# A head's weights asked for behind the turning of slot 0, and new edges of attention

## The edit

A head's weights from head 3 on wait, beside their buffer, for slot 0's turned probabilities of the head two ahead. At the start of attention the first seven groups go to seven different PSUM banks, and all four key groups come before the rotary and query groups. In the last head the copies and turnings are in another order, a part of the output product stands ahead of the turnings of slots 5 and 6, and the first output weights are asked for at an earlier group.

```diff
@@ -392,11 +392,15 @@
 
         def rotary_group(n):
 
-            return n + 2 if n < 2 else own_groups_done(n - 2) + 2
+            return n + 4 if n < 2 else own_groups_done(n - 2) + 2
 
         def queries_rotated(h, half):
 
             return 8 * (h // 2) + 4 * half + 2 + 2 * (h % 2)
+
+        def group_bank(n):
+
+            return bank(n if n < 5 else 5 + n % 2)
 
         blk = top.enter_context(nc.Block())
 
@@ -774,6 +778,8 @@
             def load_head(h):
                 if h >= 2:
                     gp.wait_ge(pj_mm, own_groups_done(h - 2) + (6 if h == 2 else 0))
+                    if h > 2:
+                        gp.wait_ge(pt_ld[0], 16 * (2 * h - 3))
                 gp.dma_start(out=wh[h % 2][:], in_=wh_t[h]).then_inc(wh_ld[h % 2], 16)
 
             def load_pair(j):
@@ -802,11 +808,13 @@
 
             def take_bank():
 
-                k = g[0] % 2
-                if g[0] >= 2:
-                    pe.wait_ge(pj_cp[k], g[0] // 2)
+                n = g[0]
                 g[0] += 1
-                return bank(5 + k)
+                if n == 5:
+                    pe.wait_ge(q_cp, 24)
+                if n >= 7:
+                    pe.wait_ge(pj_cp[n % 2], n // 2)
+                return group_bank(n)
 
             def copied_out(n):
 
@@ -950,15 +958,12 @@
                     mm.then_inc(sp_mm, 1)
 
             pe.wait_ge(a_trcp, 16)
-            pe.wait_ge(q_cp, 23)
-            project_k(0, 0)
+            for t in range(4):
+                project_k(0, t)
             pe.wait_ge(q_cp, 24)
-            project_k(0, 1)
             project_r(0, 0)
             project_r(0, 1)
             project_q(0, 0)
-            project_k(0, 2)
-            project_k(0, 3)
             project_v(0, 0)
             project_v(0, 1)
             for h in range(H):
@@ -981,8 +986,8 @@
                         project(0, 14, 20)
                         turn_probabilities(1)
                     if not more and p == 5:
+                        project(0, 20, 24)
                         turn_probabilities(2)
-                        project(0, 20, 24)
                     if not more and p == 6:
                         turn_probabilities(3)
                         project(0, 24, 30)
@@ -1016,8 +1021,9 @@
                     if not more and p == 3:
                         copied_out(own_groups_done(h) - 1)
                         project(0, 0, 14)
+            project(1, 0, 4)
             turn_probabilities(6)
-            project(1, 0, 8)
+            project(1, 4, 8)
             turn_probabilities(7)
             values(NSLOT - 4)
             project(1, 8, 16)
@@ -1112,10 +1118,10 @@
 
             def filled():
 
-                k = g[0] % 2
+                n = g[0]
                 g[0] += 1
-                ac.wait_ge(pj_mm, g[0])
-                return bank(5 + k), pj_cp[k]
+                ac.wait_ge(pj_mm, n + 1)
+                return group_bank(n), pj_cp[n % 2]
 
             def keep_r(n):
                 src, done = filled()
@@ -1163,13 +1169,11 @@
                 ac.copy(oT[:, c:c + 512], turn_ps[:, 0:512]).then_inc(ot_cp, 1)
 
             ac.wait_ge(xs_st, 16)
-            keep_k(0, 0)
-            keep_k(0, 1)
+            for t in range(4):
+                keep_k(0, t)
             keep_r(0)
             keep_r(1)
             keep_q(0, 0)
-            keep_k(0, 2)
-            keep_k(0, 3)
             keep_v(0, 0)
             keep_v(0, 1)
             for h in range(H):
@@ -1187,6 +1191,7 @@
                         keep_v(h + 1, 0)
                     if not more and p == 4:
                         copy_probabilities(0)
+                        copy_probabilities(1)
                     if not more and p == 5:
                         copy_probabilities(2)
                     if not more and p == 6:
@@ -1194,8 +1199,6 @@
                     if not more and p == 7:
                         copy_probabilities(5)
                     exponentials(8 * h + p)
-                    if not more and p == 4:
-                        copy_probabilities(1)
                     if not more and p == 6:
                         copy_probabilities(4)
                     if p == 1:
@@ -1291,8 +1294,9 @@
                 gp.dma_start(out=tile[:].rearrange("p (k n) -> p k n", k=n),
                              in_=turned[:, first:first + n, :]).then_inc(xr_ld[k], 16)
 
+            gp.wait_ge(pj_mm, rotary_group(31) + 1)
+            load_outputs(0, 0)
             gp.wait_ge(pj_mm, own_groups_done(30))
-            load_outputs(0, 0)
             load_outputs(0, 1)
             gp.wait_ge(pj_mm, own_groups_done(31))
             gp.wait_ge(pt_ld[0], 16 * (2 * H - 1))
```

## The computation

```python
xn = layernorm(x)
c_q = xn @ w_q_down                      # 1536
c_kv = xn @ w_kv_down                    # 512
k_rope = rope(xn @ w_k_rope)             # 64, one for all heads
q_nope, q_rope = c_q @ w_q_up_nope, rope(c_q @ w_q_up_rope)      # 32 heads, 128 + 64
scores = (q_nope @ w_uk_h) @ c_kv.T + q_rope @ k_rope.T
probs = softmax(causal(scores / sqrt(192)))
out = concat_h((probs @ c_kv) @ w_uv_h.T) @ w_out
g = silu(xn @ (qweight * scales + scaled_zeros).T + bias)
return x + out * g
```

## Where the time went without the edit

| | us |
|---|---|
| median of 3 runs | 2123.03 |
| the 3 runs | 2119.71, 2123.03, 2132.04 |
| the profiled execution's own time | 2134.78 |
| its span (core 2, the slowest) | 2133.2 |
| TensorE busy in it | 2077.3 (97%) |
| VectorE, ScalarE busy | 1070.4 (50%), 707.5 (33%) |

### Profiler output for the unedited kernel

One profiled execution on the slowest core, in us unless ns is written; L12 is line 12 of the kernel. 1 busy time (PEld: TensorE's weight loads), 2 busy tenths in 40 slices (PEclk: granted clock), 3 DMA queues, 4 the chain that ended last, 5 costly groups with the idle time before them and its releaser, 6 DMA issues.

```text
span 2133.2 us, 38271 instructions; the slowest of 8 cores (2111.8 to 2133.2 us)
## 1 busy us (share of the span) xinstructions
PE 2077.3 (97%) x13902; PEld 1152.1 (54%) x13902; DVE 1070.4 (50%) x2230; ACT 707.5 (33%) x1097; POOL 90.7 (4%) x144
## 2 busy tenths in 40 slices
PE   4999999889999999999999999999999999999999
PEld 3787444456666666666666654444444444444444
DVE  5673000546666666666666653334444333444433
ACT  4574101546666666666666630000000000000000
POOL 0000000000000000000000010000000000000000
PEclk9999999989999999999999999999999999999999
DMA  9968851988898878898888899999989999998984
GB/s 242 264 213 188 167 87 32 123 109 133 131 134 131 132 132 132 129 133 134 130 134 125 132 258 227 190 196 187 196 191 196 198 189 184 199 195 192 189 181 107
DMA packets 568916, 348.79 MB, mean 164 GB/s; under 512 B 465312, under 2 KB 501024, under 8 KB 563104
## 3 DMA queue, kind: packets, MB, share of 16 engines
q1 hardware_dynamic: 503888, 224.18, 54.0%
q0 software_dynamic: 46272, 88.61, 26.7%
q10 hardware_dynamic: 18576, 33.56, 4.5%
HBM read 284.87 MB, written 25.17 MB: 145 GB/s over the span
## 4 chain that ended last, share of the span: by engine, by line
PE 95%; DMA 2%; DVE 1%; ACT 1%; issue 1%; SPq 0%; DVEq 0%; ACTq 0%
PE ps_all L1362 21%; PE ps_all L1333 18%; PE ps_all L763 8%; PE ps_all L820 8%; PE ps_all L895 6%; PE ps_all L878 6%; PE ps_all L879 6%; PE ps_all L840 5%; PE ps_all L829 5%; PE ps_all L850 4%; PE ps_ka L700 2%; PE ps_kb L702 2%; PE ps_all L944 2%; PE ps_x L672 1%; DMA PT<-P 1%
## 5 line engine op out<-in xcount | busy, mean ns | idle before, releaser
L1333 PE MATMUL ps_all<-oT,wo_r 128*128 128x512 bf16 x1824 | 403.0, 379 | 0.0
L1073 DVE TENSOR_REDUCE negm<-ps_all 128x1 f32<-128x2048 f32 (+7 forms) x256 | 347.7, 1358 | 91.8 <-PE ps_all L879 77.8
L1150 ACT ACTIVATE P<-ps_all,negm 128x2048 bf16<-128x2048 f32 (+7 forms) x256 | 312.4, 1221 | 167.1 <-DVE negm L1073 148.6
L1406 ACT ACTIVATE g_t<-ps_all,bias 128x512 f32<-128x512 f32 x64 | 44.0, 687 | 780.9 <-PE ps_all L1362 780.8
L1333 PEld LDWEIGHTS ps_all<-oT,wo_r 128*128 128x128 bf16 x1824 | 178.3, 98 | 215.4 <-issue 0.2
L1448 DVE TENSOR_TENSOR g_t<-ps_all,g_t 128x512 f32<-128x512 f32 x63 | 43.6, 692 | 494.9 <-ACT g_t L1406 494.9
L1438 DVE TENSOR_SCALAR w_nat<-q_st,scz 128x128 bf16<-128x128 int32 x1024 | 268.5, 351 | 16.9 <-PE ps_x L931 14.8
L878 PE MATMUL ps_all<-kn,qn 128*128 128x512 bf16 (+1 forms) x640 | 228.9, 358 | 1.3 <-ACT P L1150 1.3
L879 PE MATMUL ps_all<-krT,qr 128*128 128x512 bf16 (+1 forms) x640 | 223.7, 358 | 0.0
L1070 DVE TENSOR_TENSOR ps_all<-ps_all,mask_sb 128x256 f32<-128x256 f32 x256 | 110.5, 432 | 179.3 <-PE ps_all L879 172.6
L895 PE MATMUL ps_all<-v,PT 128*128 128x128 bf16 x2304 | 171.0, 220 | 19.0 <-DMA PT<-P 18.9
(11 more groups left out here) (99 smaller groups left out, 2053.0 us busy)
## 6 DMA issues: line engine op xcount, KB each, us to landing
q_st<-q_t SPq DMA_DIRECT2D x62, 1024.0 KB, 7.8
xa<-x_ln SPq DMA_DIRECT2D x32, 1024.0 KB, 9.6
wo_r<-wout_t POOLq DMA_DIRECT2D x64, 512.0 KB, 7.7
wh<-wh_t POOLq DMA_DIRECT2D x32, 640.0 KB, 8.7
x_t<-x_res ACTq DMA_DIRECT2D x64, 256.0 KB, 4.6
out_own<-x_t ACTq DMA_DIRECT2D x63, 256.0 KB, 4.5
wqd_bf<-wqd_t POOLq DMA_DIRECT2D x12, 1024.0 KB, 10.8
xn_scr<-xnT_own SPq DMA_DIRECT2D x1, 8192.0 KB, 60.9
```

The costliest lines, as they stand in the source:

```text
L1073: ve.tensor_reduce(negm[h % 2][:, p:p + 1], ps_all[:, 512 * fb:512 * fb + 256 * (i + 1)], axis=AX.X, op=ALU.max, negate=True).then_inc(s_m ...
L1150: ac.activation(P[p % 4][:, 0:256 * (i + 1)], ps_all[:, 512 * fb:512 * fb + 256 * (i + 1)], AF.Exp, bias=negm[h % 2][:, p:p + 1], accum_ou ...
L1333: mm = pe.matmul(bank(P_BANKS[u % 6]), wo_r[k][:, (K % 16) * 128:(K % 16) * 128 + 128], oT[:, K * NT + hf * 512:K * NT + hf * 512 + 512], ...
```

## Measured

New time over old: 1.0169, so slower.

The changed kernel is slower: 2165.99 us median of 5 runs against 2122.24 us, ratio 1.0169, 95% interval 1.0137 to 1.0202. In some executions, of both kernels, all cores of one die ran at a lower granted clock and the time was longer, up to 2515.63 us; the ratios here leave them out (three runs of the changed kernel are left), the medians hold them, so the ratios are what is compared.

What follows compares the result with a forecast made beforehand. TensorE was taken to bound the kernel in attention. Without waits for turned probabilities the span is 2114.6 us; less 2.0 and 1.0, plus 1.6 above span, 2113 us; with 1.5 us for remaining delay, 2114.5 us, range 2109 to 2123 us.

Steps and rivals of the forecast that it cites:

- What bounds attention: TensorE, busy 264.89 of the 265 us from 600 to 865 us on core 2; gain only from its remaining waits.
- Asking some microseconds later costs nothing: Attention: delaying a head's weights was priced at nothing, as they are first read in the next head's slot 2.
- The sum: Whole kernel: 2114.6 - 2.0 - 1.0 = 2111.6 us of span, plus 1.6 us profiled time above span, 2113 us; 1.5 us added.
- The strongest other side: Attention: delayed weights hold the turning of slots 1 to 3 on some core; one 17.8 us stall stays, about 2130 us.
- The first gain: Core 2, head 1, slot 0: without 18.9 us of waits for turned probabilities, 17.8 us in one, its span is 2114.3 us.
- The seven banks at the start of attention and the reordered last head: Start of attention: copy waits of 2.1 us vanish, about 2.0 us kept; last head: work put ahead covers perhaps 1 us.

## Review

### Why the prediction was wrong

It forecast 2114.5 us (2109 to 2123) and called a slower kernel unlikely (0.07); the kernel took 2165.99 us, ratio 1.0169. A turning, below, is the DMA transpose of one slot's probabilities, P into PT.

**The main cause: the new wait on slot 0's turned probabilities moves the weight load, from head 3's on, onto slot 2's turning, and in odd heads the rotary weights' load comes right behind it.** Asked for at 5.0 us instead of 1.3 us after slot 0's turning is issued, the up-projection weights land at 11.7 us, and the rotary weights, asked for at 8.6 us as before, at 17.1 us. Slot 2 is turned at 6.6 us and used at 16.2 us, so both loads run through its turning. In odd heads its median rose from 7.4 to 9.7 us and its longest from 12.1 to 18.3 us, against 9.6 us of time; TensorE waited 57 times for slot 2 on the 8 cores (174.7 us), 56 times in odd heads; before, twice (4.6 us). The wait put alone into the kernel before gave 1.0164 (1.0120 to 1.0207), all of the loss, and the change without it 0.9979 (0.9954 to 1.0004). Holding back only the rotary weights until slot 3 had landed cut the waits for slot 2 from 57 to 5 and the ratio to 1.0012 (0.9985 to 1.0040).

**Point by point.**

- *What bounds attention* (TensorE busy 264.89 of 265 us, with few waits): right, but read as if it showed slack. It showed no idle time; it did not show how near the DMA work stood to making some. Slot 2's turning in odd heads already took up to 12.1 us with 9.6 us to go, and 2 waits for it stood in the trace before.
- *"Asking some microseconds later costs nothing"*: this is the step that failed. The sum put the delayed weights at nothing, and they carry the whole loss: the wait put alone into the kernel before cost 1.64%. I looked only at when the weights are needed, most of a head later, which held: weights asked for even later, once slot 2 had landed, cost less (1.0090, interval 1.0056 to 1.0123). What I did not price is whom the load meets at its new time. Before, the two loads were spread over slots 0 to 3; after, they met on slots 2 and 3.
- *The strongest other side* (the delayed weights meet the turning of slots 1 to 3) named the place, but as one stall of 17.8 us on some core, about 2130 us. It was a recurring cost: on the slowest core 11 waits with 36.2 us in all, none over 5.6 us.
- *The sum left out the clock.* That core's span grew by 47.3 us (2164.2 - 2116.9): waits for turned probabilities 33.9 us (36.2 - 2.3), TensorE's busy time 15.1 us (2092.7 - 2077.6) for the same 13902 matmuls, at a mean granted clock of 0.989 against 0.997, less what the new start and end of attention gave. So the waits cost nearly half as much again in slower matmuls. The clock did not fall after each of them: on this core it stayed at its 2.4 GHz level after waits of 1.23, 2.04 and 2.72 us, and went to 1.2 GHz for some microseconds at the other eight, of 2.27 to 5.63 us. With the weights held back until slot 2 had landed, the slowest core waited 23.8 us in 17 waits, of which one was over 2.6 us, and its mean clock stayed at 0.998.
- *The first gain* (18.9 us on the slowest core): the pair was rightly named, head 3's weights right behind slot 0's turning in head 1, but little of the gain was there to be had. With the new wait for head 3's weights alone no core waited for slot 0 of head 1, yet one waited 12.8 us for slot 2 of it, and the ratio was 0.9987 (0.9966 to 1.0008).
- *The seven banks at the start of attention and the reordered last head* (3.0 us together): right, slightly too high. The time from the end of the down projection to the first scores fell from between 14.8 and 14.9 us to 13.06 us on every core, and that from the last head's first scores to the first gate product from between 67.3 and 67.4 us to between 66.5 and 66.6 us on the six cores whose traces hold all matmuls: 2.6 us in all, where 2.0 and 1.0 were forecast. By the code, the work put ahead of turnings there stands ahead of a part of slot 3's and of slot 6's.

The Trainium skill, "DMA: Bandwidth & Descriptors", section "Issuing engines are not separate DMA queues", says that transfers started by different engines run on the same 16 DMA engines and interleave. The traces agree: the turning is asked for by SyncE and the weights by GpSimd, and in odd heads slot 2's turning took 9.7 us with both loads in flight against 4.6 us where both were asked for after it had landed.

### What to carry to other kernels

When a load is moved in time, list every transfer that will be in flight at the new time, with how long each takes and how long it has until its use, and price it for the tightest of them, not only for the load's own deadline. Two loads that each mostly fit beside a transfer may not fit together: look for the heads or steps in which a second one follows. A kernel with no idle time can still be a few microseconds from much of it, and a wait of some microseconds on TensorE can cost more than its length, as the clock may fall with it; here waits of about 1 us did not do that.

### What the runs showed of the hardware

- A turning by DMA and a load that meet can slow each other far beyond sharing. In head 1 of the kernel before, on core 2, with slot 0's turning, head 3's weights and the rotary weights all in flight (second row below), the core's DMA moved 61 GB/s for 16 us; right after the loads had landed, turnings alone went at 183 GB/s:

```profile
411.00:419.00 8.00, 8.00 (x53) 4.29 (x52) 4.65 (x7) 4.75 (x8) 0.82 (x2) 1.00 0.92 89
419.00:435.00 16.00, 0.46 (x3) 0.00 (x0) 2.49 (x3) 0.00 (x0) 0.24 (x1) 0.63 1.34 61
437.00:441.00 4.00, 3.76 (x23) 2.59 (x24) 0.00 (x0) 1.63 (x2) 0.00 (x0) 0.59 0.88 183
```

- The same rows show the clock: full while TensorE was busy, 0.63 on average over the 16 us in which it was nearly idle, and still 0.59 in the 4 us after it had begun again.
- The clock does not fall with every wait. Over the 6 us behind a wait of 2.04 us, one of 2.27 us and one of 5.48 us, on core 5 of the changed kernel, it was 1.00, 0.72 and 0.54:

```profile
605.80:611.80 6.00, 5.97 (x73) 4.58 (x74) 3.12 (x6) 3.63 (x6) 0.00 (x0) 1.00 1.43 165
716.00:722.00 6.00, 5.96 (x58) 4.76 (x59) 2.44 (x4) 3.15 (x6) 0.00 (x0) 0.72 0.85 174
885.70:891.70 6.00, 5.91 (x48) 4.82 (x49) 1.99 (x4) 2.12 (x4) 0.00 (x0) 0.54 0.84 172
```

- On other cores of the kernel before, the same requests at nearly the same times cost 0 to 2.1 us. Their order tells the cores apart. In that trace and the one with the new wait left out of the changed kernel, slot 0's turning in head 1 took 19.9 to 26.2 us on the three cores where head 3's weights were asked for 0.69 to 0.82 us behind it, and 6.2 to 11.4 us on the thirteen where they were asked for up to 0.75 us ahead of it or at least 1.2 us behind.
- One load is enough for it. In the changed kernel, core 2, even head 12, slot 2's turning met no rotary weights; the weights were asked for 0.28 us behind it, and TensorE waited 5.47 us:

```profile
726.78 15.12 DMA PT<-P
727.06 0.53 POOL L783 DMA_DIRECT2D wh<-wh_t  x1 [30.39 <-DMA PT<-P]
```

- The order alone does not do it: with the new wait put alone into the kernel before, slot 2's turning took only 6.6 to 10.1 us in the eight cases in which the weights were asked for 0.42 to 0.73 us behind it. What makes the difference stays open.
